# Pairing the score matmuls of two steps on TensorE in a two-layer transformer kernel

## Chip, cores and metric

The kernel runs on one core of a Trainium2 chip. The metric is device time in microseconds, the median of several runs. The core's engines are TensorE (PE; its weight loads are PEld), VectorE (DVE), ScalarE (ACT), GpSimd (POOL) and SyncE (SP, which issues most transfers). Each runs its own instruction stream in order and waits for semaphores that the others raise.

## What is computed

Two layers over x of 32 x 256 x 128 (batch, sequence, width), each an attention block and a mixture of experts, both modulated by a small conditioning vector:

```python
h = layernorm(x) * (1 + ca) + sa
x = x + ga * attention(h)      # 16 heads of 8; layer 0 adds a linear position bias, layer 1 none
h = layernorm(x) * (1 + cb) + sb
x = x + gb * experts(h)        # 16 experts of inner size 64, the top 2 of each token
                               # layer 1 adds a gated shared expert of size 256 for every token
```

Attention is a softmax over 256 keys per head. The expert part multiplies each token only with its two experts.

## The kernel before

A unit is one batch element in one layer, so there are 64 units of 256 tokens. The whole program is a sequence of steps, `range(FIRST, STEPS)` from -44 to 1188, and all engines walk through the same steps. Sixteen steps belong to one unit, one for each head: `head_at(step, 0)` gives the unit and head whose scores are computed, `head_at(step, ST_AT)` with `ST_AT = 26` the unit and head whose transposed scores are computed.

Scores are computed twice. The first time (line 1212, tile `ps_s`) they serve to find each row's maximum, which VectorE reduces (line 1619) and which goes through DRAM into the operand stack. The second time (line 1218, tile `ps_st`) they come out transposed and with the maximum subtracted, and ScalarE exponentiates them (line 874, tile `prob`). Both kinds have two banks of PSUM. So before the score matmuls of a step, TensorE waits for the maximum and for the exponential of the head two steps before (lines 1201 and 1206). The heads alternate between partitions 0 and 64, and in one step the two kinds sit in different halves of TensorE's rows. A step has four such matmuls, two of each kind.

After the scores of a step, TensorE does first the expert pieces and then the unit jobs that stand in this step. A unit's jobs are laid out by hand in `JOBS` by the step's number modulo 16: attention times values for four heads in steps 0, 4, 8 and 12 (`av0` to `av3`, line 1082), transposes of the attention output in 15 and 2 (line 1090), the normalised input's and the context's transposes in 5, the maximum's and the second norm's in 6, ranks and the shared expert's second product in 7, queries and keys in 9, the output projection and the router in 10 (lines 1132 to 1147), the shared expert's first products in 11 and 1 (layer 1 only), the maximum's transpose and the values in 14. Each job has one of two PSUM banks and takes it back when the engine that reads the former job is done (`free_bank`).

The rows that belong to one expert are collected: GpSimd scatters each token's row into a sorted buffer in DRAM (line 672) and gathers results from there later (line 693). Expert work is done for quads of four blocks. A quad has four stages on TensorE: transposes (`blocks`, line 1033), gate and up product (line 1051), transposes (`act_t`, line 1063) and down product (line 1070), in steps 0, 3, 10 and 15 of the quad, or closer together at the end of the program. Expert work of a group of units starts some 150 steps after its last unit, so the first twelve units have none beside them.

The other engines do their share of a step in a fixed order. ScalarE starts each step with the exponential and then copies the results of the jobs in this step out of PSUM (`take_o`, `take_blocks`, `take_act` and others). VectorE starts each step with the row maximum, then works on the results of the step's jobs and of quads. The two lines that set the order of ScalarE are

```python
sc.activation(prob[:, (k ^ 1) % 8, :], ps_st[k % 2][:], ACT.Exp).then_inc(exp_done, 1)   # line 874
...
take_o(u, g)                                                                             # line 878
```

Of the kernel before, what the change touches and what calls it, by code (L numbers as in the profile page):

```python
# [56 lines left out]
FIRST = -44  # L57
# [53 lines left out]
def head_at(step, after):  # L111

    n, k = divmod(step - after, H)
    return (Unit(n), k) if 0 <= n < UNITS else (None, None)
# [20 lines left out]
STEPS = max(COMBINE) + 8  # L135
# [7 lines left out]
def quad_at(step, stage):  # L143

    for quick, after in enumerate(STAGE[stage]):
        q = Quad(QUAD[step - after]) if step - after in QUAD else None
        if q and q.quick == quick:
            return q
# [18 lines left out]
def build(nc, io, out):  # L167
    with ExitStack() as ctx:
# [790 lines left out]
        def _(pe):  # L959
# [11 lines left out]
            def setup():  # L971

                pe.wait_ge(rest_loaded, 16 * REST_LOADS)
                pe.wait_ge(mod_ok, 2)
                pe.wait_ge(row_ok, ROW_STEPS)
                modulation(1)
                pe.matmul(ps_q[1][0:1, 0:D], bv[:], wo[0][:], start=True, stop=True).then_inc(bov_mm, 1)
                pe.wait_ge(bov_ok, 1)
                pe.wait_ge(mod_ok, 4)
                pe.wait_ge(row_ok, 2 * ROW_STEPS)  # L980
                pe.wait_ge(bias_ok, 6)
                pe.wait_ge(dve_const, 5)
# [39 lines left out]
            def quad_transpose(q):  # L1022

                if q.tail:
                    pe.wait_ge(tail_loaded[q.lane], (q.nth + 1) * 16)
                    if q.lane == 2 and q.nth == 0:
                        pe.wait_ge(max_done, S_DONE)
                else:
                    pe.wait_ge(blk_loaded[q.par], (q.no // 2 + 1) * 16)
                if q.no >= 2:  # L1030
                    pe.wait_ge(y_ok, q.before_bank + 1)
                for j in range(QB):
                    mm = pe.transpose(ps_lane[q.bank][:, j * P:(j + 1) * P], h_blk[q.blk][:, j * D:(j + 1) * D], ident[:])  # L1033
                mm.then_inc(blk_mm, 1)

            def quad_experts(q):

                if q.i == 0:
                    pe.wait_ge(column_ok, q.group + 1)
                pe.reg_load(regs[q.bank], column[q.group % 3][0:1, q.i * QB:(q.i + 1) * QB])  # L1040
                expert[q.bank] = [pe.snap(r, min_val=0, max_val=(E - 1) * P) for r in regs[q.bank]]

            def quad_gate_up(q):

                pe.wait_ge(blk_t_ok, q.no + 1)
                b = ps_lane[q.bank]
                for j in range(QB):
                    w = bass.ds(expert[q.bank][j], P)
                    if q.layer == 0:
                        pe.matmul(b[:, j * P:(j + 1) * P], ones_b[:], b_stack[:, w], start=True, stop=False)  # L1050
                    mm = pe.matmul(b[:, j * P:(j + 1) * P], h_blk_t[q.lane][:, j * P:(j + 1) * P], wgu[q.layer][:, w],  # L1051
                                   start=q.layer == 1, stop=True)
                mm.then_inc(gu_mm, 1)
# [33 lines left out]
            def out_transpose(u, t):  # L1087
                pe.wait_ge(o_ok, u.count(4, 4))
                for g in range(H // 4):
                    mm = pe.transpose(columns(f"o_t{t}")[:, g * P:(g + 1) * P], o_sb[u.par][:, g, t * P:(t + 1) * P], ident[:])  # L1090
                mm.then_inc(ot_mm, 1)
# [95 lines left out]
                                       start=c == 0, stop=c == FC - 1)  # L1187
                return mm

            for step in range(FIRST, STEPS):  # L1190
                us, j = head_at(step, 0)
                ut, k = head_at(step, ST_AT)
                if us:
                    if us.no == 0 and j == 0:
                        pe.wait_ge(ali_back, 96)
                    if j == 0:
                        pe.wait_ge(stk_loaded[us.par], (us.no // 2 + 1) * 64)
                        if us.no in (B, B + 1, B + 2):
                            pe.wait_ge(zeros_in, 32 * (us.no - B + 1))
                    if us.no * H + j >= 2:  # L1200
                        pe.wait_ge(max_done, us.count(16, j - 1))
                if ut:
                    if k % 8 == 0:
                        pe.wait_ge(mx_loaded[k // 8], ut.count(32, 32))
                    if k >= 2 or ut.has(1):
                        pe.wait_ge(exp_done, ut.count(16, k - 1))
                    elif k == 0:
                        pe.wait_ge(row_ok, 2 * ROW_STEPS)
                for t in range(TT):
                    if us:  # L1210
                        hp, r0 = j // 2, 64 * (j % 2)
                        mm = pe.matmul(ps_s[j % 2][:, t * S:(t + 1) * S], q_stk[us.tri][r0:r0 + R_BIAS, hp, t * P:(t + 1) * P],  # L1212
                                       k_stk[us.tri][r0:r0 + R_BIAS, hp, :], start=True, stop=True)
                        if t == TT - 1:
                            mm.then_inc(s_mm, 1)
                    if ut:
                        hp, r1 = k // 2, 64 * (1 - k % 2)
                        mm = pe.matmul(ps_st[k % 2][:, t * S:(t + 1) * S],  # L1218
                                       k_stk[ut.tri][r1:r1 + R_MAX, hp, t * P:(t + 1) * P],
                                       q_stk[ut.tri][r1:r1 + R_MAX, hp, :], start=True, stop=True)  # L1220
                        if t == TT - 1:
                            mm.then_inc(st_mm, 1)
                if step == SETUP:
                    setup()
                q = quad_at(step, "blocks")
                if q:
                    if q.no == 0:
                        pe.wait_ge(bias_back, 16)
                    quad_transpose(q)
                    quad_experts(q)  # L1230
                q = quad_at(step, "gate_up")
                if q:
                    quad_gate_up(q)
                q = quad_at(step, "act_t")
                if q:
                    quad_act(q)
                q = quad_at(step, "down")
                if q:
                    quad_down(q)
                units = dict(standing(step))  # L1240
                if units:
                    free_bank(step)
                for g in range(H // 4):
                    if f"av{g}" in units:
                        probs_values(units[f"av{g}"], g)
                for t in range(TT):
                    if f"o_t{t}" in units:
                        out_transpose(units[f"o_t{t}"], t)
                if "h_t" in units:
                    mm = transpose_h(units["h_t"])  # L1250
                if "ctx_t" in units:
                    mm = transpose_ctx(units["ctx_t"])
                if "h_t" in units or "ctx_t" in units:
                    mm.then_inc(h_ctx_mm, 1)
                if "qk" in units:
                    project_qk(units["qk"])
                if "max_t0" in units:
                    max_transpose(units["max_t0"], 0)
                    project_v(units["v"]).then_inc(mxt0_v_mm, 1)
                if "max_t1" in units:  # L1260
                    mm = max_transpose(units["max_t1"], 1)
                if "h2_t" in units:
                    mm = transpose_rows(units["h2_t"])
                if "max_t1" in units or "h2_t" in units:
                    mm.then_inc(mxt1_h2_mm, 1)
                if "wo" in units:
                    mm = project_out(units["wo"])
                if "router" in units:
                    mm = router(units["router"])
                if "wo" in units or "router" in units:  # L1270
                    mm.then_inc(wo_rt_mm, 1)
                for c in range(FC):
                    if f"sh{c}" in units:
                        shared(units[f"sh{c}"], c)
                if "owner" in units:
                    mm = owner_row(units["owner"])
                if "rank" in units:
                    mm = ranks(units["rank"])
                if "sh_dn" in units:
                    mm = shared_down(units["sh_dn"])  # L1280
                if "rank" in units or "owner" in units:
                    mm.then_inc(rank_dn_mm, 1)


        @block.vector
# [454 lines left out]
```

## Time and profile before

| what | value |
| --- | --- |
| median of 3 runs | 1831.8 us (1829.61 to 1835.53) |
| profiled execution, its own time | 1837.76 us |
| span of the profiled execution | 1836.0 us |
| TensorE busy (matmuls) | 1509.2 us, 82% |
| VectorE busy | 1343.8 us, 73% |
| ScalarE busy | 1168.5 us, 64% |
| GpSimd busy | 1004.2 us, 55% |
| mean granted TensorE clock | 0.917 of full speed |

A profile tells, for one execution, when each instruction ran on its engine and what ended the idle time before it. TensorE's clock is granted by the chip at one of two levels, 2.4 GHz (1.00) or 1.2 GHz (0.50), and the profile lists the granted share. Busy time of pipelined matmuls counts their overlap once, so a busy TensorE isn't one at its peak.

### The profile page before, as it was taken

The numbers are of one execution on the slowest core, as the hardware profiler recorded it, in microseconds if no ns is written. First come the engines' busy times: TensorE is split into PE (matmuls) and PEld (weight loads), VectorE is DVE, ScalarE is ACT, GpSimd is POOL, SyncE is SP. The second block draws the span as 40 slices with busy tenths as digits, with TensorE's granted clock in tenths as the row PEclk, the third lists the DMA queues.
The fourth block names the chain that finished last, engine by engine and source line by source line (L and its number), as shares of the span: only waits on it lengthen the run. The fifth ranks groups of instructions, "written<-read, shape, count | busy, mean of one in ns | idle before, by whom it ended". The sixth has DMA issues, their size and how long they took to land.

```text
span 1836.0 us, 44855 instructions
## 1 busy us (share of the span) xinstructions
PE 1509.2 (82%) x13909; PEld 920.6 (50%) x13909; DVE 1343.8 (73%) x4032; ACT 1168.5 (64%) x2708; POOL 1004.2 (55%) x1376
## 2 busy tenths in 40 slices
PE   2788887899898889988999989998899888875532
PEld 1244443455455545554565555655555545554532
DVE  5688986787777877878788887888788666643312
ACT  1488875777677666766677766776677666552322
POOL 1223245524656766466646766476646771586453
PEclk9999987999999888989899999999999889987756
DMA  6666664455455554555445554456455654434333
GB/s 194 166 165 146 159 157 96 119 128 122 111 129 124 132 134 111 134 126 132 115 123 128 133 129 119 124 130 140 111 128 136 146 134 104 101 108 124 107 90 95
DMA packets 392007, 234.70 MB, mean 128 GB/s; under 512 B 29007, under 2 KB 380561, under 8 KB 391267
## 3 DMA queue, kind: packets, MB, share of 16 engines
q1 hardware_dynamic: 356675, 188.82, 43.1%
q0 software_dynamic: 16384, 33.59, 6.7%
q10 hardware_dynamic: 18720, 9.44, 1.9%
q8 instruction: 121, 1.98, 0.5%
q14 instruction: 107, 0.88, 0.2%
HBM read 123.49 MB, written 108.17 MB: 126 GB/s over the span
## 4 chain that ended last, share of the span: by engine, by line
PE 50%; DVE 17%; issue 10%; POOL 9%; DMA 5%; another core or an unknown queue 4%; ACT 3%; SPq 2%; POOLq 0%; DVEq 0%; ACTq 0%
PE ps_s L1212 11%; PE ps_job L1082 9%; DVE mx L1619 7%; PE ps_q L1051 4%; PE ps_q L1070 4%; PE ps_q L1033 3%; PE ps_q L1063 2%; POOL slot_dram L672 2%; PE ps_job L1178 2%; PE ps_job L1090 2%; PE ps_job L1186 2%; POOL y_in L693 2%; DMA gate_b<-row_dram 2%; PE ps_job L1103 1%
## 5 line engine op out<-in xcount | busy, mean ns | idle before, releaser
L1619 DVE TENSOR_REDUCE mx<-ps_s 128x2 f32<-128x512 f32 x1024 | 689.8, 683 | 194.9 <-PE ps_s L1212 140.9
L874 ACT ACTIVATE prob<-ps_st 128x512 f32<-128x512 f32 x1024 | 600.8, 593 | 133.1 <-PE ps_st L1218 110.3
L1212 PE MATMUL ps_s<-k_stk,q_stk 51*128 51x256 bf16 x2048 | 406.2, 285 | 86.9 <-DVE mx L1619 54.3
L1218 PE MATMUL ps_st<-q_stk,k_stk 53*128 53x256 bf16 x2048 | 403.4, 283 | 4.0 <-ACT prob L874 4.0
L1082 PE MATMUL ps_job<-prob,v_ext 128*32 128x256 f32 x4096 | 294.5, 408 | 24.3 <-issue 19.9
L672 POOL DMA_INDIRECT slot_dram<-h_row,slot x256 | 256.4, 1001 | 72.5 <-issue 64.5
L1212 PEld LDWEIGHTS ps_s<-k_stk,q_stk 51*128 51x128 bf16 x2048 | 118.9, 95 | 344.2 <-issue 168.2
L693 POOL DMA_INDIRECT y_in<-y_dram,slot x224 | 222.6, 994 | 97.5 <-issue 50.9
L807 ACT ACTIVATE o_sb<-ps_job 128x256 f32<-128x256 f32 x256 | 97.1, 379 | 199.7 <-PE ps_job L1082 140.8
L1082 PEld LDWEIGHTS ps_job<-prob,v_ext 128*32 128x32 f32 x4096 | 116.0, 114 | 136.9 <-issue 67.8
L636 POOL TENSOR_SCALAR ln_ve<-ln_mv 128x2 f32<-128x2 f32 x128 | 29.1, 227 | 228.1 <-DVE ln_mv L1386 220.9
L716 POOL TENSOR_TENSOR qk_rest<-qk_f,qk_part 128x512 f32<-128x512 f32 x64 | 74.5, 1164 | 140.8 <-ACT qk_part L905 140.0
L1051 PE MATMUL ps_q<-wgu,h_blk_t 128*128 x704 | 120.8, 304 | 3.2 <-issue 3.1
L1218 PEld LDWEIGHTS ps_st<-q_stk,k_stk 53*128 53x128 bf16 x2048 | 117.6, 95 | 11.5 <-ACT prob L874 5.3
L720 POOL TENSOR_TENSOR qk_part<-qk_rest,qk_part 128x512 bf16<-128x512 f32 x64 | 75.0, 1172 | 67.5 <-ACT qk_part L909 66.4
L1051 PEld LDWEIGHTS ps_q<-wgu,h_blk_t 128*128 128x128 f32 x704 | 102.4, 201 | 13.6 <-issue 11.9
L1070 PE MATMUL ps_q<-wd,act_t 128*128 x704 | 104.1, 293 | 1.5 <-ACT act_t L847 1.2
L1033 PE MATMUL ps_q<-ident,h_blk 128*128 128x128 f32 x376 | 70.5, 316 | 40.9 <-DMA h_blk<-slot_dram 32.9
L638 POOL TENSOR_TENSOR ln_rs<-ln_ve,neg_half 128x2 f32<-128x2 f32 x128 | 92.3, 721 | 10.7
L1070 PEld LDWEIGHTS ps_q<-wd,act_t 128*128 128x128 f32 x704 | 88.7, 197 | 17.7 <-issue 17.7
L1090 PE MATMUL ps_job<-ident,o_sb 128*128 128x128 f32 x512 | 84.2, 289 | 0.8 <-issue 0.5
L711 POOL TENSOR_TENSOR act<-th_sb,u_sb 128x256 f32<-128x256 f32 x48 | 35.2, 734 | 83.6 <-DVE th_sb L1560 82.6
(211 smaller groups left out, 2924.5 us busy)
## 6 DMA issues: line engine op xcount, KB each, us to landing
part_dram<-qk_part SPq DMA_DIRECT2D x128, 192.0 KB
q_stk<-part_dram SPq DMA_DIRECT2D x128, 192.0 KB
k_stk<-part_dram SPq DMA_DIRECT2D x128, 192.0 KB
h_blk<-slot_dram SPq DMA_DIRECT2D x94, 256.0 KB
y_dram<-y_sb SPq DMA_DIRECT2D x88, 256.0 KB
part_dram<-qk_part SPq DMA_DIRECT2D x128, 128.0 KB
mod_in<-row_dram SPq DMA_DIRECT2D x64, 192.0 KB
slot_dram<-sh_out ACTq DMA_DIRECT2D x18, 512.0 KB, 4.2
```

What stands on the lines that cost most here:

```text
L672: pool.indirect_dma_start(slot_dram[u.group % 3], bass.IndirectOffsetOnAxis(ap=slot[u.group][:, i:i + 1], axis=0), h2_row[u.no % len(h2_ro ...
L693: pool.indirect_dma_start(y_rows[y_buf(u)[0]][:, j // 2, j % 2, :], None, y_dram[u.group % 3], bass.IndirectOffsetOnAxis(ap=slot[u.group][ ...
L807: sc.activation(o_sb[u.par][:, g, :], ps_job[BANK[f"av{g}"]][:, 0:S], ACT.Copy).then_inc(o_ok, 1)
L874: sc.activation(prob[:, (k ^ 1) % 8, :], ps_st[k % 2][:], ACT.Exp).then_inc(exp_done, 1)
L1033: mm = pe.transpose(ps_lane[q.bank][:, j * P:(j + 1) * P], h_blk[q.blk][:, j * D:(j + 1) * D], ident[:])
L1051: mm = pe.matmul(b[:, j * P:(j + 1) * P], h_blk_t[q.lane][:, j * P:(j + 1) * P], wgu[q.layer][:, w], start=q.layer == 1, stop=True)
L1070: mm = pe.matmul(ps_lane[q.bank][:, j * P:(j + 1) * P], act_t[q.lane][:, j * P:(j + 1) * P], wd[q.layer][:, bass.ds(expert[q.bank][j], P)] ...
L1082: mm = pe.matmul(columns(f"av{g}")[32 * i:32 * i + 32, 0:S], v_ext[u.par][:, kt, h, :], prob[:, h % 8, kt * S:(kt + 1) * S], start=kt == 0 ...
L1090: mm = pe.transpose(columns(f"o_t{t}")[:, g * P:(g + 1) * P], o_sb[u.par][:, g, t * P:(t + 1) * P], ident[:])
L1212: mm = pe.matmul(ps_s[j % 2][:, t * S:(t + 1) * S], q_stk[us.tri][r0:r0 + R_BIAS, hp, t * P:(t + 1) * P], k_stk[us.tri][r0:r0 + R_BIAS, hp ...
L1218: mm = pe.matmul(ps_st[k % 2][:, t * S:(t + 1) * S], k_stk[ut.tri][r1:r1 + R_MAX, hp, t * P:(t + 1) * P], q_stk[ut.tri][r1:r1 + R_MAX, hp, ...
L1619: dve.tensor_reduce(mx[:, hp // 4, :, 4 * par + hp % 4], ps_s[j % 2][:].rearrange("p (t s) -> p t s", s=S), AX_X, ALU.max).then_inc(max_do ...
```

## The change

The body of TensorE's loop over steps is cut into two functions. `scores(step)` holds the waits and the four score matmuls, `jobs(step)` everything after them. The loop walks over pairs of steps and calls both `scores`, then both `jobs`. The first step of a pair is even. All instructions, waits and semaphore counts stay, and the streams of all other engines stay as they are.

```diff
-            for step in range(FIRST, STEPS):
+            def scores(step):
+
                 us, j = head_at(step, 0)
                 ut, k = head_at(step, ST_AT)
...
+            def jobs(step):
+
                 if step == SETUP:
                     setup()
                 q = quad_at(step, "blocks")
...
+            for step in range(FIRST, STEPS, 2):
+                scores(step)
+                scores(step + 1)
+                jobs(step)
+                jobs(step + 1)
```

## Rows read from the trace of the kernel before

**Rows 1.** Stretch sums: us, busy time (x instructions) of each engine, granted clock, DMA.

```profile
66.50:249.40 182.90, 159.91 (x1709) 80.82 (x1711) 158.42 (x477) 146.95 (x338) 56.23 (x104) 0.99 0.62 150
215.80:232.60 16.80, 15.08 (x172) 8.01 (x173) 15.37 (x52) 14.18 (x35) 5.71 (x12) 1.00 0.68 172
249.40:1560.00 1310.60, 1165.85 (x10959) 703.14 (x10958) 1041.66 (x3109) 905.57 (x2106) 777.45 (x1066) 0.93 0.53 126
1150.90:1172.90 22.00, 22.00 (x216) 13.39 (x215) 19.92 (x63) 18.12 (x42) 7.79 (x15) 1.00 0.54 129
```

**Rows 2.** TensorE's waits in the span: us in total, times, longest us.

```profile
PE ps_s L1212 <- DVE mx L1619: 54.3, 90, 4.2
...
PE ps_s L1212 <- ACT prob L874: 14.2, 30, 1.4
```

**Rows 3.** TensorE timeline: start us, us, engine, line, operation, tiles (x merged).

```profile
228.00 0.28 PE L1212 MATMUL ps_s<-k_stk,q_stk 51*128 51x256 bf16 x1
...
228.23 0.27 PE L1212 MATMUL ps_s<-k_stk,q_stk 51*128 51x256 bf16 x1
...
913.06 0.28 PE L1212 MATMUL ps_s<-k_stk,q_stk 51*128 51x256 bf16 x1
...
913.39 0.66 PE L1063 MATMUL ps_q<-ident,act 128*128 128x128 f32 x4
913.98 0.28 PE L1212 MATMUL ps_s<-k_stk,q_stk 51*128 51x256 bf16 x1
...
945.49 0.66 PE L1063 MATMUL ps_q<-ident,act 128*128 128x128 f32 x4
945.99 0.60 PE L1090 MATMUL ps_job<-ident,o_sb 128*128 128x128 f32 x4
```

**Rows 4.** Timeline round an attention-value job, TensorE and ScalarE.

```profile
229.24 1.07 PE L1082 MATMUL ps_job<-prob,v_ext 128*32 128x256 f32 x16 [0.62 <-issue]
230.24 0.28 PE L1212 MATMUL ps_s<-k_stk,q_stk 51*128 51x256 bf16 x1
...
230.37 0.38 ACT L807 ACTIVATE o_sb<-ps_job 128x256 f32<-128x256 f32 x1 [0.82 <-PE ps_job L1082]
230.70 0.60 ACT L874 ACTIVATE prob<-ps_st 128x512 f32<-128x512 f32 x1
```

**Rows 5.** Timeline, VectorE with the TensorE work round it; [idle before <- releaser].

```profile
218.99 0.69 DVE L1619 TENSOR_REDUCE mx<-ps_s 128x2 f32<-128x512 f32 x1
219.59 0.25 DVE L1423 RECIPROCAL den_r<-ps_job 128x16 f32<-128x16 f32 x1
...
219.73 0.28 PE L1212 MATMUL ps_s<-k_stk,q_stk 51*128 51x256 bf16 x1 [0.43 <-DVE mx L1619]
...
220.08 1.28 DVE L1619 TENSOR_REDUCE mx<-ps_s 128x2 f32<-128x512 f32 x2
...
226.88 0.23 PE L1132 MATMUL ps_job<-bo_stack,ones_b 128*128 128x128 bf16 x1
...
228.10 0.42 DVE L1641 TENSOR_TENSOR att_tmp<-ps_job,mod_in 128x256 f32<-128x256 f32 x1 [0.43 <-PE ps_job L1147]
...
229.05 0.67 DVE L1619 TENSOR_REDUCE mx<-ps_s 128x2 f32<-128x512 f32 x1
```

**Rows 6.** Timeline of step 14, TensorE and ScalarE.

```profile
230.80 0.28 PE L1096 MATMUL ps_job<-ident_b,mx_part 128*16 128x128 bf16 x2
...
231.65 0.28 PE L1212 MATMUL ps_s<-k_stk,q_stk 51*128 51x256 bf16 x1
...
232.28 0.36 ACT L769 ACTIVATE mx_t<-ps_job 16x256 bf16<-16x256 bf16 x1
...
232.81 0.57 ACT L874 ACTIVATE prob<-ps_st 128x512 f32<-128x512 f32 x1
```

**Rows 7.** Stretch sums round a fall of the clock, columns as in rows 1.

```profile
275.00:278.40 3.40, 1.31 (x12) 0.57 (x8) 1.42 (x4) 1.14 (x3) 2.72 (x3) 1.00 0.40 114
278.40:292.00 13.60, 12.28 (x79) 4.95 (x80) 7.65 (x22) 7.28 (x16) 4.53 (x8) 0.50 0.25 69
```

## Prediction

> **What bounds the kernel now.** I read three views in this order. First the stretch sums, because the span falls into stretches with different limits. One unit without expert work lasts 16.8 us with TensorE busy 15.1, VectorE 15.4 and ScalarE 14.2 of it: three engines nearly full, none alone the bound [rows 1]. One unit with expert work, measured where nothing else interferes, lasts 22.0 us with TensorE busy all 22.0 of them [rows 1]. Over all 52 units with expert work (249 to 1560 us) TensorE is busy 1165.9 of 1310.6 us, so 144.7 us, 2.8 us a unit, are waits [rows 1]. The second view is TensorE's waits: the largest is the score matmul's wait for the row maximum of two heads earlier, 54.3 us in the whole span [rows 2]. So today the look-ahead of two score banks mostly suffices. The third view is the timeline of single steps; it gives every price below.
>
> **What the change removes on TensorE.** Write S for the scores of a step (four matmuls) and J for its jobs and expert pieces; e is the even step of a pair, o the odd one. Before: Se Je So Jo. After: Se So Je Jo. Nothing is added: the same instructions and the same waits in another order (1233 steps from -44, so the last pair's second step is an empty one); TensorE issues no transfers, and the loads of expert numbers into its registers move with their pieces. A lone S takes 0.33 us until the first job matmul, and two S with no job between start 0.23 us apart, so joining them saves 0.10 [rows 3]. Four expert transposes take 0.59 us when S follows and 0.50 when a job follows [rows 3]; I count up to 0.25 us per pair whose both steps have jobs (0.10 for S, 0.09 for the job that ends, 0.06 for the one that starts without S before it, as an estimate). Where Je is an attention-value job (4 of 8 pairs), no row shows what follows it directly; I take 0.10 there, with 0 and 0.25 as ends. Odd steps are empty in 4 of 8 pairs without expert work, and in about 1.5 (first layer) or 0.5 (second) with it, so some 400 pairs gain, 41 to 102 us if TensorE were always the bound.
> The row shows that a change from scores to jobs costs TensorE time. The Trainium skill, TensorEngine Tiling (Array Packing), Key Properties, says that changing the tiling mode drains the engine, and the 64-row scores and full-array jobs are two modes. By that rule alone the kernel gets faster; this is the first rival, and its price is worked out below from the rows.
>
> **What the change moves: the loop through ScalarE and VectorE.** ScalarE does, in each step, first the exponential of that step's scores, then the copies out of that step's jobs. VectorE does first the row maximum, then the job's results. Both orders stay. S of step n waits for the exponential and the maximum of step n-2. So the exponential of o stands behind the copy of Je, and S of o+2 stands behind the exponential of o. Before, a job had two whole steps (S, J, S, J) in which its copy and the next exponential could run before a score matmul needed them. After, between the end of Je and S of o+2 there are only Jo and one S. The loop So, Je, copy of Je, exponential of o, S of o+2 closes over two steps instead of three. That So's scores are ready early brings nothing, since the engine that reads them is queued behind Je. This is the term that decides.
> The loop's price with an attention-value job: 0.33 (S) + 1.00 (job) + 0.13 to the copy's start + 0.33 from there to the exponential's start + 0.60 for it [rows 4] + about 0.1 until S (0.05 is shown after a maximum [rows 5], the estimate for an exponential is a little above it) = 2.5 us. TensorE's own way over the pair is 0.33 + 1.00 + Jo + 0.23 = 1.56 + Jo. So Jo must be about 0.95 us or the pair waits.
>
> **The unit without expert work, pair by pair** (steps of a unit 0 to 15).
> (0,1), Je attention values, Jo empty: 2.5. (12,13): the same. (4,5): Jo about 0.6, still 2.5.
> (8,9): Jo is the query and key projection; I take 1.1 us, after the nearest row, the output projection below; TensorE-limited, 2.65.
> (2,3): Je four transposes (0.59 as in rows 3), then VectorE's normalising 0.49 and the maximum 0.69 [rows 5]: 0.33 + 0.59 + 0.10 + 0.49 + 0.69 + 0.05 = 2.25.
> (10,11): Je output projection and router, 1.12 us (226.88 to 228.00); VectorE starts 0.10 later, needs 0.95 for its results before it comes to the maximum, 0.67 for that [rows 3, 5]: 0.33 + 1.12 + 0.10 + 0.95 + 0.67 + 0.05 = 3.2.
> (14,15): Je 0.85 us, then two copies in 0.53 before the exponential [rows 6]: 0.33 + 0.85 + 0.13 + 0.53 + 0.60 + 0.1 = 2.55. (6,7): the same two copies behind four transposes: 2.3.
> Sum 20.4 against 16.8 us, +3.6 a unit. The stretch 66.5 to 249.4 us holds eleven such units; the first has no second score, so ten count: **+36 us**.
>
> **The units with expert work.** Here Jo is longer, because the planner fills odd steps with expert pieces. TensorE's own way shrinks by some 1.2 us a unit (eight pairs at about 0.15). Against it stand the loops, excess over TensorE's own way: (2,3) about 0.6, (4,5) 0.4, (8,9) 0.1, (10,11) 0.55 (3.2 against 0.56 + 1.0 + 1.1), (12,13) 0.4, (14,15) 0.55; (0,1) and (6,7) stay TensorE-limited. In every second unit step 8 carries two expert pieces as well, and their two copies (0.5 each, estimated as an exponential's spacing) stand before the next exponential: 0.9 instead of 0.1. Together 2.6 to 3.4, net +1.4 to +2.2; I take 1.8, 94 us over 52 units. But 2.8 us a unit of waits are there already. Some are the same waits for the same engines and will be covered by the new ones; others (late products on GpSimd, gathered rows) shrink when steps get longer. The trace before can't show the share. Ends: nothing absorbed, +94; all absorbed, 0, or -62 if even the 1.2 us a unit gain comes through. I take half: **+47 us**.
>
> **Clock.** In the stretch 275.0 to 278.4 us TensorE was busy 1.3 of 3.4 us at the full clock, and for the 13.6 us after it the granted clock was 0.50, the 1.2 GHz level [rows 7]. After the change the units without expert work have pairs with TensorE busy only half of the time, such as (2,3): 1.15 of 2.25. Ends: 0, and +50 if half of these ten units ran at 1.2 GHz (S and Je, some 1.2 us a pair, double: 9.6 us a unit). I take **+5**, nearest the unit of rows 1, which keeps the full clock at 0.90 busy.
>
> The stretch from 1560 us on and the start hardly have paired scores: nothing there. The profiled execution took 1837.8 us (span 1836.0); 1837.8 + 36 + 47 + 5 = 1926. The median of the runs shown is 6 us lower, so I predict **1920 us**.
>
> **Rivals.**
> Faster, by the mode changes: if ScalarE's and VectorE's copies were done before Jo ends, only the saved TensorE time counts: 41 to 102, say 71 us times TensorE's busy share of 0.89 in rows 1, about 63 us, hence 1769 us. It decides from Jo of about 0.95 us up; half of the odd steps of rows 1's first unit are empty. Against it stands ScalarE's and VectorE's unchanged order. Chance 0.08.
> Slower, but absorbed: the new waits take the place of those there in all units with expert work; only the ten units pay: 1838 + 36 - 6 = 1868, and 1850 if some of the saved TensorE time remains. Chance 0.17.
> Slower, and the clock falls: the waits let it go to 1.2 GHz often; +50 in the ten units and as much again if one pair in ten of the others pays 1.2 us (42 pairs): 1970 to 2020. Chance 0.13.
> Nothing measurable, gain and loops cancel: 0.04.
> Forecast, 1885 to 1965: 0.58.
>
> **How the numbers follow.** A measurement of this kernel tells 0.3% from no change. Faster 0.08, same 0.04, slower 0.58 + 0.17 + 0.13 = 0.88. The range takes in the forecast, most of the absorbed case and most of the clock case: 1850 to 2010.
>
> **What would show it.** In the profile after: score matmuls in groups of eight with starts 0.11 us apart; TensorE's wait for ScalarE's exponential grows from a small one to one of its largest, and the wait for the maximum grows beyond 54 us, both at the second scores of a pair; a unit without expert work takes about 20 us; ScalarE's and VectorE's busy times stay and their shares fall. The prediction is wrong if units without expert work stay under 18 us, if TensorE's waits for these two stay near today's, or if jobs wait for something that the pairing makes late (bank hand-backs, GpSimd) that I costed at nothing because each still has a whole pair between. One is the row maxima's trip through DRAM: it leaves TensorE in step 14 and is wanted in step 26; if that cover were gone, the scores would wait for the load.

## The result and the profile after

The changed kernel takes 2061.1 us (median of 10 runs, 2047.73 to 2072.22) against 1833.4 us of the kernel before beside it (10 runs): 1.124 times as long, 95% interval 1.1204 to 1.1277. The direction was forecast, the size was not: the prediction said 1920 us, range 1850 to 2010.

The first view is the stretch sums, cut at the same units as rows 1: the units without expert work (step by step the same work as the first of rows 1), one of them at full clock, the units with expert work (third of rows 1), and the same undisturbed unit as the fourth of rows 1. Columns: window, us; busy us (instructions) of PE, PEld, DVE, ACT, POOL; granted clock; DMA share; GB/s.

```profile
66.00:297.10 231.10, 179.80 (x1709) 88.10 (x1711) 166.26 (x477) 147.12 (x339) 57.44 (x106) 0.90 0.52 121
256.09:276.43 20.34, 14.98 (x170) 7.91 (x171) 16.27 (x51) 14.25 (x34) 5.68 (x12) 1.00 0.59 142
297.10:1763.10 1466.00, 1181.22 (x10957) 730.09 (x10958) 1033.01 (x3106) 893.62 (x2103) 773.25 (x1061) 0.91 0.47 112
1313.55:1337.12 23.57, 21.61 (x215) 13.47 (x216) 19.77 (x62) 17.54 (x42) 7.18 (x15) 1.00 0.48 114
```

The profiled span grew from 1836.0 to 2046.3 us, by 210.3. The units without expert work hold 231.10 - 182.90 = 48.2 of it, those with expert work 1466.0 - 1310.6 = 155.4, the start and the end the other 6.7. In the second and largest part TensorE's busy time rose by 15.4 us (1165.85 to 1181.22), so its waits rose by 140.0, from 144.7 to 284.8 us.

TensorE's waits, us in total, times, longest (rows 2 answer to the first two):

```profile
PE ps_s L1213 <- DVE mx L1629: 181.7, 175, 3.8
PE ps_s L1213 <- ACT prob L874: 126.5, 156, 3.9
...
PE ps_s L1213 <- issue: 23.9, 25, 4.0
```

The wait for the maximum went from 54.3 to 181.7 us, that for the exponential from 14.2 to 126.5. The same two waits in the units with expert work alone, in the kernel before and then in the changed one:

```profile
PE ps_s L1212 <- DVE mx L1619: 38.9, 64, 2.4
...
PE ps_s L1212 <- ACT prob L874: 9.0, 19, 1.4
```

```profile
PE ps_s L1213 <- DVE mx L1629: 141.4, 132, 3.8
PE ps_s L1213 <- ACT prob L874: 102.1, 111, 3.9
```

Together they rose from 47.9 to 243.5 us, by 196, which is more than the 140 by which all waits rose. TensorE's other listed waits in the two stretches fell from 92.2 to 38.3 us, among them that for GpSimd's products (15.1 us before, none listed after). So some 54 us of the old waits made room for the new ones. The other engines do the same work in a longer time; their busy times are within 1% of those of before and their shares fall:

```profile
PE 1545.2 (76%) x13909; PEld 957.4 (47%) x13909; DVE 1344.1 (66%) x4032; ACT 1157.6 (57%) x2708; POOL 1001.6 (49%) x1376
```

Both loops can be read from the timeline of a unit without expert work. First the pair of steps 10 and 11, where the even step's job is output projection and router:

```profile
268.19 0.27 PE L1213 MATMUL ps_s<-k_stk,q_stk 51*128 51x256 bf16 x1
...
268.51 0.23 PE L1132 MATMUL ps_job<-bo_stack,ones_b 128*128 128x128 bf16 x1
...
269.18 0.52 PE L1147 MATMUL ps_job<-wr,h_t 128*128 128x16 f32 x4
...
269.74 0.42 DVE L1651 TENSOR_TENSOR att_tmp<-ps_job,mod_in 128x256 f32<-128x256 f32 x1 [0.66 <-PE ps_job L1147]
...
270.68 0.67 DVE L1629 TENSOR_REDUCE mx<-ps_s 128x2 f32<-128x512 f32 x1
...
271.41 0.28 PE L1213 MATMUL ps_s<-k_stk,q_stk 51*128 51x256 bf16 x1 [1.39 <-DVE mx L1629]
```

The scores of the odd step start at 268.19. Their maximum could be taken at once, but VectorE first takes the results of the even step's job, which ends at 269.70, and comes to it at 270.68. TensorE's next second scores start at 271.41: 3.22 us after the first ones, 1.39 of them a wait. The next pair (12 and 13) has the loop through ScalarE, from 271.41 to 273.89, 2.48 us:

```profile
271.73 1.07 PE L1082 MATMUL ps_job<-prob,v_ext 128*32 128x256 f32 x16
...
272.87 0.38 ACT L807 ACTIVATE o_sb<-ps_job 128x256 f32<-128x256 f32 x1 [1.93 <-PE ps_job L1082]
273.15 0.59 ACT L874 ACTIVATE prob<-ps_st 128x512 f32<-128x512 f32 x1
...
273.89 0.27 PE L1213 MATMUL ps_s<-k_stk,q_stk 51*128 51x256 bf16 x1 [0.76 <-ACT prob L874]
```

ScalarE is idle for 1.93 us before the copy at 272.87, with the odd step's scores lying ready, because its order puts the copy of the even step's job first.

### The profile page after: what moved, and what is told of

It reads as the page before. It is cut to its first block, busy times and chain, and to the rows that moved or that the text cites. A ratio compares the mean times of both kernels' runs of the same rounds, so it can differ in the third digit from the quotient of the medians.

```text
span 2046.3 us, 44855 instructions
## 1 busy us (share of the span) xinstructions
PE 1545.2 (76%) x13909; PEld 957.4 (47%) x13909; DVE 1344.1 (66%) x4032; ACT 1157.6 (57%) x2708; POOL 1001.6 (49%) x1376
## 4 chain that ended last, share of the span: by engine, by line
PE 46%; DVE 19%; issue 12%; ACT 8%; another core or an unknown queue 7%; POOL 5%; DMA 1%; SPq 1%; ACTq 0%; DVEq 0%; POOLq 0%
PE ps_job L1082 11%; PE ps_s L1213 8%; DVE mx L1629 8%; ACT prob L874 4%; PE ps_q L1051 4%; PE ps_q L1070 3%; PE ps_job L1090 2%; PE ps_q L1063 2%; PE ps_job L1186 2%; PE ps_job L1133 2%; PE ps_q L1033 2%; PE ps_job L1178 2%; POOL slot_dram L672 1%; PE ps_st L1219 1%
## 5 line engine op out<-in xcount | busy, mean ns | idle before, releaser
L1213 PE MATMUL ps_s<-k_stk,q_stk 51*128 51x256 bf16 x2048 | 405.8, 294 | 337.3 <-DVE mx L1629 181.7
L1213 PEld LDWEIGHTS ps_s<-k_stk,q_stk 51*128 51x128 bf16 x2048 | 131.1, 97 | 571.5 <-DVE mx L1629 359.7
L1082 PE MATMUL ps_job<-prob,v_ext 128*32 128x256 f32 x4096 | 312.1, 428 | 0.0
L1219 PEld LDWEIGHTS ps_st<-q_stk,k_stk 53*128 53x128 bf16 x2048 | 126.2, 97 | 16.8 <-ACT prob L874 7.9
L1051 PE MATMUL ps_q<-wgu,h_blk_t 128*128 x704 | 127.9, 318 | 0.0
L1051 PEld LDWEIGHTS ps_q<-wgu,h_blk_t 128*128 128x128 f32 x704 | 108.4, 212 | 10.7 <-issue 8.3
L1070 PEld LDWEIGHTS ps_q<-wd,act_t 128*128 128x128 f32 x704 | 93.1, 206 | 19.0 <-issue 19.0
L769 ACT ACTIVATE mx_t<-ps_job 16x256 bf16<-16x256 bf16 x128 | 47.4, 370 | 89.9 <-PE ps_job L1140 60.9
L638 POOL TENSOR_TENSOR ln_rs<-ln_ve,neg_half 128x2 f32<-128x2 f32 x128 | 92.2, 720 | 10.7
```

Source lines behind the costliest of these rows:

```text
L638: pool.tensor_tensor(ln_rs[i][:], ln_ve[i][:], neg_half[:], ALU.pow).then_inc(ln_rstd[i], 1)
L1070: mm = pe.matmul(ps_lane[q.bank][:, j * P:(j + 1) * P], act_t[q.lane][:, j * P:(j + 1) * P], wd[q.layer][:, bass.ds(expert[q.bank][j], P)] ...
L1082: mm = pe.matmul(columns(f"av{g}")[32 * i:32 * i + 32, 0:S], v_ext[u.par][:, kt, h, :], prob[:, h % 8, kt * S:(kt + 1) * S], start=kt == 0 ...
L1219: mm = pe.matmul(ps_st[k % 2][:, t * S:(t + 1) * S], k_stk[ut.tri][r1:r1 + R_MAX, hp, t * P:(t + 1) * P], q_stk[ut.tri][r1:r1 + R_MAX, hp, ...
```

## The experiments

The first four change the order on one engine after the other. The theory: the time is lost in the loop over the even step's job, ScalarE's copy or VectorE's results, and the exponential or maximum behind them. The rival: paired issue itself costs the time (waits for banks, bunched work), whatever the other engines' order is.

**Pairs from the odd step.**

```diff
-            for step in range(FIRST, STEPS, 2):
+            for step in range(FIRST - 1, STEPS, 2):
                 scores(step)
```

> Pairs on TensorE start with the odd step instead of the even one; nothing else differs from the changed kernel. Theory of the loop (the exponential and the maximum of a pair's second step stand behind the results of the first step's jobs): the attention-value jobs now come second in their pair, and half of the first steps have no job in units without expert work, so such a unit takes 16.2 us again instead of about 21; in units with expert work step 7's ranks and shared product (results 1.0 us on VectorE before the maximum) and step 9's projection come first and still cost; 22.5 us for a clean one, against 22.0 before and 23.6 in the changed kernel. Whole time 1830 to 1910, say 1870 us. Rival, the bunching of eight score matmuls itself costs (late jobs, colder clock), whichever step comes first: 2030 to 2090 us, units without expert work 20 to 22 us.

Measured: 1908.7 us, 1.049 of before [1.0443, 1.0536], at the upper end of what the loop theory said and far from the rival. The even steps, which carry the attention-value jobs, now come last in their pair, and the loop runs over the shorter odd ones. A unit without expert work takes 17.3 us (16.2 were expected).

**ScalarE: both exponentials first.** For each pair ScalarE does the two exponentials, then the copies of both steps.

```diff
-            for step in range(FIRST, STEPS):
+            for step in range(FIRST, STEPS, 2):
+                exponential(step)
+                exponential(step + 1)
+                copies(step)
+                copies(step + 1)
```

> The changed kernel, with ScalarE also doing both exponentials of a pair before the copies of both steps; VectorE stays. Theory of the loop: pairs limited by a copy and an exponential (0/1, 4/5, 12/13, 14/15, 8/9) are freed, those limited by VectorE (2/3 and 10/11) stay; a unit without expert work 18.7 us, whole time 1920 to 1980, say 1950 us; TensorE's waits for the exponential fall from 126 to under 40 us, those for the maximum stay near 180 or grow. Rival, the bunching itself costs: no change within 30 us of 2061.

Measured: 1920.4 us, 1.059 [1.0512, 1.0661], the lower edge of what was expected.

**VectorE: both maxima first.** The same on VectorE, ScalarE in its old order.

```diff
-            for step in range(FIRST, STEPS):
+            for step in range(FIRST, STEPS, 2):
+                maximum(step)
+                maximum(step + 1)
+                results(step)
+                results(step + 1)
```

> The changed kernel, with VectorE also doing both row maxima of a pair before the results of both steps; ScalarE stays. Theory of the loop: pairs 2/3 and 10/11 are freed, those behind a copy stay at 2.5 us; a unit without expert work 18.4 us, whole time 1930 to 2010, say 1970 us; TensorE's waits for the maximum fall from 182 to under 60 us, those for the exponential stay near 126 or grow. Rival, the bunching itself costs: no change within 30 us of 2061.

Measured: 1909.8 us, 1.051 [1.046, 1.0555], a larger gain than expected.

**Both.** The last two diffs together.

> The changed kernel with both exponentials first on ScalarE and both maxima first on VectorE. Theory of the loop: no exponential or maximum stands behind a job's result of its own pair any more, the pair costs TensorE's own time; a unit without expert work 16.5 us, a clean one with expert work 21 us (22.0 before), whole time 1770 to 1850, say 1810 us. Rival, the bunching itself costs: no change within 30 us of 2061.

Measured: 1802.7 us, 0.992 [0.9893, 0.9941], faster than before by less than 1%. TensorE's waits in the three kernels, in this order: ScalarE's order changed,

```profile
PE ps_s L1223 <- DVE mx L1639: 190.8, 198, 4.3
...
PE ps_s L1223 <- ACT prob L871: 13.6, 31, 2.5
```

VectorE's order changed,

```profile
PE ps_s L1213 <- ACT prob L874: 159.2, 230, 4.3
PE ps_s L1213 <- DVE mx L1628: 38.0, 69, 3.1
```

and both:

```profile
PE ps_s L1223 <- DVE mx L1638: 72.1, 173, 3.1
...
PE ps_s L1223 <- ACT prob L871: 11.9, 26, 1.1
```

Each engine's order carries its own wait: one edit takes the wait for that engine back to about what it was in rows 2 and leaves the other, and only with both is the loss gone. That is shown, and the rival falls. The loops are not free everywhere: a unit without expert work still takes 18.60 us, where 16.5 was expected and 16.80 was taken before, and the wait for the maximum stays above the 54.3 us of rows 2. What paired issue saves TensorE, once the engines follow, is seen in the undisturbed unit with expert work: 21.39 us in the kernel with both edits against 22.04 us before, some 0.08 us a pair.

```profile
1133.94:1155.33 21.39, 21.16 (x215) 13.89 (x217) 19.24 (x63) 17.55 (x41) 7.51 (x15) 1.00 0.51 123
```

The Trainium skill, TensorEngine Tiling (Array Packing), Key Properties, says that a change of tiling mode drains the engine; the direction agrees, but no run here shows apart that the drain is what was saved. It is 3% of this unit. At 0.65 us a unit it would be 34 us over 52 units, so the 41 to 102 us that the prediction counted were too much.

**Do the waits add, or does a free pair take them up?** The prediction let half of the loss in the units with expert work be absorbed. Two kernels pair four of the eight pairs of a unit each.

```diff
             for step in range(FIRST, STEPS, 2):
-                scores(step)
-                scores(step + 1)
-                jobs(step)
-                jobs(step + 1)
+                if (step - FIRST) % 4 == 0:      # == 2 in the other half
+                    scores(step)
+                    scores(step + 1)
+                    jobs(step)
+                    jobs(step + 1)
+                else:
+                    scores(step)
+                    jobs(step)
+                    scores(step + 1)
+                    jobs(step + 1)
```

> Four of the eight pairs of a unit are issued together (steps 0 and 1, 4 and 5, 8 and 9, 12 and 13 of each unit); the other four keep the order of before. What is to be told apart: whether the wait of a pair adds to the time by itself, or is taken up where the steps beside it have time to spare. If waits simply add, this kernel and its other half (steps 2 and 3, 6 and 7, 10 and 11, 14 and 15) together lose what the changed kernel loses, about 228 us, some 90 to 130 us each: 1910 to 1945 us by the 1818 us of before in the last set. If a free pair between two closed ones takes up a part, as the prediction's halving of the sum supposed, the two halves lose clearly less than 228 together, some 30 to 75 us each: 1850 to 1890 us.

> The other half: steps 2 and 3, 6 and 7, 10 and 11, 14 and 15 of each unit are issued together, the rest as before. Waits that add: with the first half 228 us in all, this one 90 to 130 us above before. Waits that are taken up by a free pair beside: 30 to 75 us above before, and the sum of both halves at most 150 us.

Measured: 1910.4 us (1.046 [1.0414, 1.0501]) and 1921.3 us (1.051 [1.0478, 1.0551]), 81 and 92 us above the 1829.2 of before beside them. The sum, 173, lies between the two expectations (at least 180, at most 150). The undisturbed unit decides more sharply; first the one half, then the other:

```profile
1216.13:1238.94 22.81, 22.14 (x215) 13.49 (x216) 20.09 (x62) 17.81 (x42) 7.12 (x13) 1.00 0.50 117
```

```profile
1207.57:1230.48 22.91, 21.72 (x220) 13.52 (x217) 19.66 (x62) 17.89 (x42) 7.53 (x13) 1.00 0.53 133
```

Against 22.04 us before these are +0.77 and +0.87, together 1.64; all pairs give +1.53. In this unit, which had no waits before, nothing is taken up by a free pair. In a unit without expert work the halves give 18.66 and 18.16 us, +1.9 and +1.4 of the +3.5. Over the whole kernel some 55 us appear only when all pairs are closed. The traces put most of that into the loops: in the units with expert work the waits for maximum and exponential rise from 47.9 us to 122.7 and to 128.8 in the halves, by 156 together, and by 196 in the changed kernel. That is what one expects if a free pair takes up a part there, here about a fifth.

**The units with expert work alone.** Pairs from step 192 on, the old order before it.

```diff
-                if (step - FIRST) % 4 == 0:
+                if step >= 192:
```

> Steps are paired from step 192 on only (the units with expert work); the eleven units before it keep the order of before. If the two stretches lose by themselves, this kernel loses what the changed one loses from unit 12 on, 156 us up to 1763 us and 7 us behind: a ratio to before of 1.08 to 1.095. If the late units lost because the early ones end late (transfers that arrive at another time, a clock that is already low), it is under 1.06.

Measured: 1979.4 us, 1.090 [1.0849, 1.0948], as the first theory said: the late units lose by themselves, not because the early ones end late. In the profiled execution they take 1444.4 us, 134 more than in rows 1, where the changed kernel has 155 more.

**GpSimd's indirect transfers.** In units whose clock stays full, some lose more than the undisturbed one. Unit 41 goes from 25.34 to 29.11 us, +3.8; before, then after:

```profile
966.18:991.52 25.34, 23.56 (x235) 15.01 (x232) 21.59 (x64) 18.63 (x45) 16.11 (x23) 1.00 0.53 122
```

```profile
1102.27:1131.38 29.11, 23.03 (x231) 15.09 (x231) 21.69 (x65) 18.68 (x46) 17.68 (x24) 1.00 0.53 113
```

GpSimd is busy for 17.68 us in it, for 7.18 in the undisturbed unit: it has indirect transfers beside it. Two kernels put plain transfers in their place, one made from before, one from the changed kernel. They leave out the routing of the rows to the experts; all other work stays.

```diff
-                pool.indirect_dma_start(slot_dram[u.group % 3], bass.IndirectOffsetOnAxis(...), h2_row[...]...)
+                r = i % (slot_dram[0].shape[0] // 128) * 128
+                pool.dma_start(slot_dram[u.group % 3][r:r + 128, :], h2_row[...]...)
...
-                pool.indirect_dma_start(y_rows[...], None, y_dram[u.group % 3], bass.IndirectOffsetOnAxis(...))
+                r = i % (y_dram[0].shape[0] // 128) * 128
+                pool.dma_start(y_rows[...], y_dram[u.group % 3][r:r + 128, :])
```

> The kernel before, with GpSimd's 512 indirect transfers (scatter of rows into the expert slots, gather of the results) replaced by plain transfers of the same size to fixed rows on the same queue. This leaves out the routing of the rows, so the result is another function than the reference; all other work stays. It is the yardstick for the next kernel. The indirect transfers fill 510 us of GpSimd (256 + 254 us in the trace). Theory that they delay VectorE: 10 to 40 us faster than before. Theory that they don't: within 10 us of before.

> The changed kernel with the same replacement (routing left out, all else kept). Disputed is why the units with expert work lose 2.4 to 2.9 us each, where the working of the prediction gave 1.8 before any of it was taken up. Theory A: GpSimd's indirect transfers (about 1 us each) delay short operations of VectorE, which lie in the closed loop of a pair; then without them the changed kernel loses only 120 to 165 us against the kernel before with the same replacement. Theory B: the loops through ScalarE and VectorE are longer there for another reason; then the difference between the two stays at 195 to 240 us.

Measured: 1643.3 us, 0.900 of before [0.8961, 0.9035], and 1823.3 us, 0.9975 [0.9947, 1.0002]. The first was a surprise: the indirect transfers cost the kernel before 186 us. The difference between the two is 180 us, between the expectations of theory A (120 to 165) and theory B (195 to 240), so the indirect transfers explain some 48 of the 228 us by the medians (35 us in the profiled units with expert work, 155 less 120). The units with expert work in the two, before and changed:

```profile
252.40:1447.80 1195.40, 1115.86 (x10960) 679.99 (x10958) 1034.03 (x3108) 910.25 (x2103) 601.03 (x1065) 0.97 0.56 138
```

```profile
307.70:1623.10 1315.40, 1115.22 (x10958) 693.88 (x10958) 1033.87 (x3108) 891.09 (x2104) 601.56 (x1063) 0.96 0.52 125
```

Waits (window less TensorE busy) go from 79.5 to 200.2 us, +120.7, and busy time is the same. So 65 of the 144.7 us of waits in rows 1 came with the indirect transfers. The waits for maximum and exponential go from 39.4 to 191.7 us, by 152 (196 with the indirect transfers), and the others in the list from 35.2 to 5.7. So in both pairs of kernels the loops add more than the net figure, and old waits give way to a part of it. Unit 41 alone, in the same two kernels, 24.50 and 27.33 us:

```profile
901.47:925.97 24.50, 23.48 (x235) 15.02 (x232) 21.43 (x66) 18.16 (x44) 12.77 (x23) 1.00 0.56 134
```

```profile
1029.56:1056.89 27.33, 22.98 (x231) 15.12 (x232) 21.91 (x65) 19.02 (x46) 13.82 (x25) 1.00 0.53 116
```

It loses 2.8 us there instead of 3.8.

**The order of the two engines without pairs.** TensorE's loop as in the kernel before, ScalarE and VectorE with the two diffs above.

> TensorE's order of before, but ScalarE does the exponentials of two steps ahead of the copies of both, and VectorE the two maxima ahead of the results of both, as in the kernel that took 0.992 of before with paired scores. If that gain came from the order of ScalarE and VectorE alone, this one is as fast or faster: 0.98 to 0.995. If it came from the paired scores, which now have engines that follow them, this one is slower than before: the copy of the even step's job waits for the exponential of the odd step, whose scores TensorE issues behind that job; 1.00 to 1.05, about 0.3 us in each of some 450 pairs, less what stands in the shade of other work.

Measured: 2002.0 us, 1.102 [1.097, 1.1074], slower than expected. The copy of the even job now waits for scores that TensorE issues behind that job, and TensorE waits for its job banks instead:

```profile
PE ps_job L1092 <- DVE ctx_sb L1437: 45.4, 38, 3.1
...
PE ps_job L1092 <- DVE att_tmp L1655: 31.3, 23, 1.5
PE ps_job L1092 <- ACT mx_t L769: 28.1, 51, 1.1
```

The gain of the kernel with both edits is therefore not the other engines' order: TensorE's new order and the new order of the two others each cost time alone and gain a little together.

**Odd pairs on all three engines.** In all three loops:

```diff
-            for step in range(FIRST, STEPS, 2):
+            for step in range(FIRST - 1, STEPS, 2):
```

> Pairs that begin with the odd step, on all three engines (scores, exponentials and maxima of steps 1 and 2, 3 and 4 and so on first, then jobs, copies and results of both). The even steps have the attention-value jobs, so each of these now comes last in its pair, and its copy stands in the open stretch before the next exponential. Pairs from the odd step cost 87 us less than pairs from the even one with the other engines in the old order (1.049 against about 1.125); with them in the new order the loop is closed over two steps in both, so I expect little: 0.975 to 1.01, units without expert work 16.5 to 18.6 us.

Measured: 1800.8 us, 0.991 [0.9883, 0.9941]. A unit without expert work takes 16.77 us, what it took before.

**Pairs on all three engines from step 192 on.** Before it the old order on all three; shown for ScalarE:

```diff
             for step in range(FIRST, STEPS, 2):
-                exponential(step)
-                exponential(step + 1)
-                copies(step)
-                copies(step + 1)
+                if step >= 192:
+                    exponential(step)
+                    exponential(step + 1)
+                    copies(step)
+                    copies(step + 1)
+                else:
+                    for one in (step, step + 1):
+                        exponential(one)
+                        copies(one)
```

> Old order on all engines up to step 192, then paired scores, exponentials and maxima. In the run with all three paired throughout, the units 2 to 11 took 182.5 us against 167.5 of before, and the units 12 to 62 took 1262.5 against 1310.4. If the stretches stand by themselves, this kernel keeps the second and not the first: 15 us less than that kernel, a ratio of 0.978 to 0.99. If the low clock simply falls elsewhere, it is no faster than 0.99.

Measured: 1794.7 us, 0.987 [0.9818, 0.9919], inside the expectation and the lowest ratio of the versions that keep the indirect transfers, though its interval overlaps those of the other two with all three orders changed. Its two stretches:

```profile
83.20:250.20 167.00, 145.77 (x1637) 75.76 (x1634) 146.76 (x452) 140.53 (x323) 53.12 (x100) 1.00 0.65 156
250.20:1525.00 1274.80, 1112.69 (x10954) 712.62 (x10956) 1039.51 (x3106) 900.39 (x2103) 775.82 (x1063) 0.95 0.54 129
```

1274.8 us stand where rows 1 have 1310.6. The kernel paired throughout on all three engines needed 1262.5 us for the late stretch, at a clock of 0.96, so what the old order saves early is in part lost again late.

## Why the prediction was right in direction and short in size

- **The loops.** Right in kind, and right in size where the clock stayed full and no expert work stood beside them. The unit without expert work at full clock takes 20.34 us (20.4 forecast, from 16.8), and its pairs at full clock lie within 0.05 us of the forecast ones: 2.48, 2.26, 2.48, 2.26, 2.62, 3.22, 2.48 and 2.54 us for 2.5, 2.25, 2.5, 2.3, 2.65, 3.2, 2.5 and 2.55. Ten such units give +35 (10 times 20.34 less 16.80), forecast +36. In the undisturbed unit with expert work the net loss is +1.53 us (+1.4 to +2.2 forecast), but its waits are 1.96 us, under the 2.6 to 3.4 forecast, so part of that agreement is luck. That the loops are the cause is shown by the four orders above.
- **The units with expert work: the sum that failed.** The prediction's +47 us were four terms; measured are +155:

  | term, us over the 52 units | forecast | measured |
  | --- | --- | --- |
  | new waits in the loops | +156 (135 to 177) | +196 |
  | TensorE's saved time | -62 | -28 (estimate) |
  | old waits that make room | -47 | -54 |
  | low clock | 0 | +44 (estimate) |

  The measured terms add up to 158 us; the 2 over are rounding and waits too short for the list. Three steps failed, all in the same direction: the clock was put at nothing in these units, TensorE's saving was taken twice too large, and the loops came out 40 us too small. The halving, which the prediction itself doubted, was about right, and for its second reason: other waits, GpSimd's late products among them, shrank.
- **The two estimates.** They rest on one assumption, that TensorE's work takes twice as long at 1.2 GHz as at 2.4. TensorE was busy for 165.3 us at the lower level in this stretch before and for 252.7 after; half of each, 82.7 and 126.4 us, is the price, 44 more. At full clock its work would then be 1083.2 us before and 1054.9 after, 28 less, 0.54 us a unit instead of the 1.2 forecast. The kernel before with plain transfers supports the assumption: its clock was 0.97 there instead of 0.93, and the same estimate gives 1082.7 us. In the undisturbed unit, at full clock, TensorE's busy time fell by 0.43 us (22.04 to 21.61) in the changed kernel and by 0.88 (to 21.16) where the engines follow.
- **The loops' 40 us.** With plain transfers the same two waits rose by 152 us, inside the forecast 135 to 177. So the excess appears only beside the indirect transfers, whose delays (last section) stand in no price of the prediction. The clock was also lower there (0.91 against 0.96), so how much each does is open.
- **The clock in the units without expert work, +5.** Too small. The granted clock of that stretch went from 0.99 [rows 1] to 0.90, and 48.2 - 35.4 = 13 us over the ten loops are left. Only one of the ten units kept the full clock; the others took 19.8 to 23.0 us at 0.80 to 0.96. The bounds were right (0 to 50), the value taken was not: I picked the end nearest a unit that never waits. The executions of the changed kernel show the link too: from 2047.7 us at a mean granted clock of 0.895 to 2072.2 at 0.872, with few exceptions the longer the lower the clock.
- **The sum.** The three terms of the prediction were 88 us, the profiled spans differ by 210, so 122 are missing: 108 in the units with expert work, 7 in those without, 7 at the start and end. The median lies another 13 us above the profiled execution. The range broke where the clock, the smaller saving and the longer loops came together; it had let them err one at a time.
- **The signs to look for.** The two growing waits, some 20 us a unit at full clock and the falling shares of ScalarE and VectorE came as said. Score matmuls in groups of eight 0.11 us apart did not come in general: in the unit shown only one pair has them (steps 10 and 11), in the other seven the second scores wait first. None of the waits costed at nothing (banks, maxima through DRAM) is among the large ones of the profile after.

The fall of the clock, in the profile after, in a unit without expert work:

```profile
92.30:99.10 6.80, 4.61 (x56) 2.27 (x60) 4.44 (x9) 5.01 (x11) 1.16 (x1) 1.00 0.93 183
99.10:105.90 6.80, 6.28 (x47) 2.85 (x42) 3.39 (x9) 4.24 (x10) 1.15 (x1) 0.50 0.38 103
```

TensorE was busy 4.61 of 6.80 us at 2.4 GHz, and the following 6.8 us were granted 1.2 GHz. In rows 1 the unit of this kind was busy 15.08 of 16.80 us, and the stretch kept 0.99. The busy share alone doesn't tell when the clock falls: the unit at full clock in the first view of the profile after was busy 14.98 of 20.34 us and kept 1.00.

## What to carry to other kernels

When one engine's order is changed, draw the loop it closes with the in-order engines that read its results, and give those engines the matching order, or the gain turns into waits: the same edit was 12% slower alone and 1% faster with all three orders changed. Old waits can make room for new ones, but compare waits by what they wait for, before and after: the net figure hid 54 us of that here. Where a change makes waits on TensorE, the clock is a term of the sum, not a rival.

## What the runs showed of the hardware

**TensorE's results are handed over late beside GpSimd's indirect transfers.** A stretch of the kernel before, at the start of the units with expert work; all four engines in order of time, TensorE first, then VectorE, ScalarE and GpSimd:

```profile
274.96 0.30 PE L1218 MATMUL ps_st<-q_stk,k_stk 53*128 53x256 bf16 x1
274.97 0.29 PE L1212 MATMUL ps_s<-k_stk,q_stk 51*128 51x256 bf16 x1
...
277.49 0.27 PE L1212 MATMUL ps_s<-k_stk,q_stk 51*128 51x256 bf16 x1 [1.11 <-DVE mx L1619]
...
276.02 0.69 DVE L1619 TENSOR_REDUCE mx<-ps_s 128x2 f32<-128x512 f32 x1 [2.19 <-PE ps_s L1212]
...
276.75 0.60 ACT L874 ACTIVATE prob<-ps_st 128x512 f32<-128x512 f32 x1 [1.09 <-PE ps_st L1218]
...
275.07 0.96 POOL L672 DMA_INDIRECT slot_dram<-h_row,slot  x1 [0.30 <-issue]
276.33 0.96 POOL L672 DMA_INDIRECT slot_dram<-h_row,slot  x1 [0.31 <-issue]
```

The last scores end at 275.26. VectorE is idle and starts the maximum at 276.02; ScalarE, idle from 275.66, starts the exponential at 276.75. The maximum ends at 276.71, and TensorE, waiting for it, starts at 277.49. Usually these take some 0.04 to 0.14 us. Over the whole trace of before I took the starts that end a wait of 0.15 us or more for TensorE. For VectorE, 89 with an indirect transfer under way when TensorE ends come on average 0.40 us after that end (one in ten 1.06 or more), 184 without one 0.08. For ScalarE they are 0.45 (147) and 0.09 (402). With plain transfers they are 0.04 and 0.05 whether a transfer is under way or not. The trace's semaphore records narrow it down: VectorE and ScalarE start some 0.02 us after TensorE's semaphore is raised, with and without a transfer, and it is the raise that comes late (0.38 us after the end for VectorE's starts, against 0.05). VectorE's own raises come 0.01 us after its end in either case. The ends on TensorE are modelled by the profile, so the records don't tell whether its work ended late or was told of late. VectorE's maximum itself is no longer beside them (0.68 us in both). Why is open. That it goes with the indirect form and not with the bytes or the number of transfers follows from the pair of kernels, but the plain ones also went to fixed rows and kept GpSimd busy for less time (288 us instead of 510).

**What the indirect transfers cost in all.** 186 us of 1829, although GpSimd is far from being the bound in the profile. How much of it comes from the late hand-overs was not separated. In the profiled units with expert work it is 115 us: 65 of waits, and 50 of TensorE's busy time, which was shorter with the granted clock at 0.97 instead of 0.93. The end of the program, where the transfers themselves stand on the path, has 83 us: from the end of the last of the units in rows 1 to the end of the span 276 us before and 193 with plain transfers.
